# The residual addition of a quantised feed-forward network moves from VectorE to GpSimd

## The chip, the core and the metric

The kernel runs on one core of a Trainium2 chip. The core has a matrix engine (TensorE, PE in the profile, with its weight loads as PEld), an engine for elementwise work and reductions (VectorE, DVE), one for activation functions (ScalarE, ACT), a programmable one (GpSimd, POOL) and one that here only issues transfers (SyncE, SP). Each engine takes its instructions in program order, and semaphores order the engines among themselves. The metric is the device time of one execution in microseconds, the median of several runs.

## The reference

Two layers act on 16 images of 16x16 pixels with 192 channels, that is 4096 tokens. The change lies in the second of the four sub-layers, the quantised feed-forward network with its residual, and its result feeds the layer norm of the attention:

```python
x = x + L0_conv(ln(x))                        # low-rank convolution with gated experts
t = tokens(x)
t = t + L0_ffn(ln(t))                         # the quantised network: this "+" is what the change moves
x = image(t)
x = x + L1_attention(ln(x))                   # 12 heads of 16, relative positions; needs mean and variance of t
x = x + L1_moe(ln(x))                         # one shared and three routed experts

def L0_ffn(t):                                # 192 -> 768 -> 192
    a1, a2 = alpha_a1.mean(), alpha_a2.mean()
    xq  = round(clip(t / a1, -8, 7))
    wq1 = round(clip(w1 / alpha_w1[:, None], -8, 7))
    h   = gelu(xq @ wq1.T * alpha_w1 * a1 + b1)       # exact gelu, then clipped to +-10
    hq  = round(clip(h / a2, -8, 7))
    wq2 = round(clip(w2 / alpha_w2[:, None], -8, 7))
    return hq @ wq2.T * alpha_w2 * a2 + b2
```

## The kernel before

The tokens stay in one tile `x` of the on-chip memory SBUF, as 32 tiles of 128 tokens, 4 bytes a value. A chunk is 4 of them (512 tokens), so there are 8 chunks. The program is written by hand, one instruction stream for each engine, with semaphores (`then_inc`, `wait_ge`) between them; nothing is reordered, so what stands in a stream is what that engine does next.

The quantised network runs from about 85 to 148 us. `ffn_step(n, ...)` is written once for each engine and handles chunk n in a pipeline over chunks: while chunk n's hidden values are made, the output of chunk n-1 is finished, chunk n+1 is quantised, and chunk n-2 gets its statistics for the layer norm of the attention. Steps 2 to 5 are in a hardware loop of two steps a round on each engine.

On VectorE a step is, in this order (L numbers are lines of the kernel before):

- `rounded` and `clipped` (L965, L972) quantise the next chunk's normalised values from `xqf` over `xqb` to `xq`;
- `next_statistics(n - 2)` (L1009, L1011) takes the sums of chunk n-2 after the wait for its residual (`f_res`, named f_residual in the listings), and `next_moments(n - 2)` (L1018, L1020) makes mean and variance from them, after the wait for `n_steps` (n_norm_steps), which says that GpSimd is done with the first three of its operations on the chunk before;
- `hidden_low(n, 0)`, `hidden_high(n, u, 0)` (L985, L991) clip the first half of the hidden values, already rounded by ScalarE, into `hq`;
- `scaled_output(n - 1)` (L998, twice) scales the matrix product of chunk n-1 from PSUM, the accumulator memory, into the SBUF tile `ys`, and counts `f_ys` (f_yscaled) after each half;
- `hidden_round(n)` (L978) scales the second half of the hidden values in place for rounding;
- `ffn_residual(n - 1)` (L1004) adds `ys` to `x`, one instruction of 128x768 values, both operands in SBUF;
- `hidden_low(n, 1)` and `hidden_high(n, u, 1)` (L985, L991) clip the second half, after which TensorE may start chunk n's output.

ScalarE's step (L1407 to L1429) normalises chunk n+1 into `xqf`, applies six gelus (L1424), rounds the first half of the hidden values (L1429) and copies the transposed chunk for TensorE (L1413). Its fourth gelu waits until VectorE has read the second half of the chunk before in `hidden_low(n, 1)`.

On GpSimd `next_norm(n)` (L686 to L694) makes scale and shift of the layer norm from the mean and variance of chunk n: six operations on 128x4 values or fewer, one of them a power (L688). Six chunks pass through its loop. Behind the loop GpSimd sets ones in the value tile (L700), makes a low part of the projection's weights (L723), adds the projection's bias to chunks 0 and 1 (`add_proj_b`, L707) and reorders queries for the attention (`turn_queries`, L718, eight copies).

The last chunk's output is finished by `ffn_tail`, inside the first round of `inputs`, which makes queries, keys and values. SyncE waits for all eight residuals (`FFN_DONE` on `f_res`) before it loads constant rows of keys into `ka`, a tile that shares memory with the network's; then it writes the first queries and keys out (`write_heads`), and ScalarE may refill the tile `qk` only when that has landed (`qk_out`).

Of the kernel before, what the change touches and what calls it, by code (L numbers as in the profile page):

```python
# [5 lines left out]
ALU = mybir.AluOpType  # L6
# [20 lines left out]
CT = 4  # L27
CN = CT * P
CHUNKS = TILES // CT
# [83 lines left out]
def past(engine, semaphore, count):  # L113

    if not isinstance(count, int) or count > 0:
        engine.wait_ge(semaphore, count)
# [18 lines left out]
def build(nc, a, out, qk_rows):  # L135
    ctx = ExitStack()
    with ctx:
# [7 lines left out]
        x = sb("x", [P, TILES, C])  # L145
# [136 lines left out]
        ys = ffn("ys", [P, CT, C])  # L282
# [282 lines left out]
        def _(gp):  # L565
# [116 lines left out]
            def next_norm(n, u):  # L682
# [10 lines left out]
                gp.tensor_tensor(ln_rstd[:, ts], ln_tmp[:, u, 1, :], ones[:, 0:CT], ALU.mult)  # L693
                gp.tensor_tensor(ln_shift[:, ts], ln_tmp[:, u, 2, :], negone[:, 0:CT], ALU.mult).then_inc(n_shift, 1)  # L694

            with gp.Fori(0, CHUNKS // 2 - 1, 1) as it:
                for u in range(2):
                    next_norm(it * 2 + u, u)
            gp.wait_ge(f_hq, 2 * CHUNKS)
            gp.memset(V[:, :, :, HD:HD + 1], 1.0).then_inc(v_set, 1)  # L700
# [2 lines left out]
            def add_proj_b(n):  # L703
                past(gp, n_pb, n)
                gp.wait_ge(n_norm, n + 1)
                gp.tensor_tensor(carry_g[:, 3:4], negone[:, 0:1], negone[:, 0:1], ALU.mult)
                gp.tensor_tensor(x[:, bass.ds(n * CT, CT), :], x[:, bass.ds(n * CT, CT), :],  # L707
                                 proj_b[:, :].unsqueeze(1).broadcast_to([P, CT, C]), ALU.add).then_inc(n_pb, 1)
# [14 lines left out]
            gp.tensor_tensor(wproj[:, 1:4:2, :], projs[:, :, :], wproj[:, 0:4:2, :], ALU.subtract).then_inc(w_lo, 1)  # L723
            add_proj_b(0)
            add_proj_b(1)
            for it in range(B // QB):
                if 0 < it < B // QB - 1:
                    next_norm(it + CHUNKS - 3, 0)
                turn_queries(it, 0)
                turn_queries(it, 1)  # L730
                if it:
                    add_proj_b(2 * it)
                    add_proj_b(2 * it + 1)
# [73 lines left out]
        def _(dve):  # L807
# [184 lines left out]

            def scaled_output(n):

                for g in range(2):
                    dve.wait_ge(f_y, 2 * n + g + 1)
                    y = Z[:, g * 512:g * 512 + 2 * C].rearrange("p (t d) -> p t d", d=C)
                    dve.tensor_tensor(ys[:, 2 * g:2 * g + 2, :], y, s2[:, :].unsqueeze(1).broadcast_to([P, 2, C]),  # L998
                                      ALU.mult).then_inc(f_ys, 1)

            def ffn_residual(n):
                dve.wait_ge(f_ys, 2 * n + 2)
                ts = bass.ds(n * CT, CT)
                dve.tensor_tensor(x[:, ts, :], x[:, ts, :], ys[:, :, :], ALU.add).then_inc(f_res, 1)  # L1004

            def next_statistics(n, u):

# [15 lines left out]
            def ffn_step(n, u, before, following):  # L1023

                if following and before:
                    rounded(n + 1)
                    clipped(n + 1, 1 - u)
                if before > 1:
                    next_statistics(n - 2, u)
                    next_moments(n - 2, u)  # L1030
                hidden_low(n, 0)
                hidden_high(n, u, 0)
                if before:
                    scaled_output(n - 1)
                if not following:
                    low_parts(n_hi, 1, 0, in_T[0], n_lo)
                hidden_round(n)
                if before:
                    ffn_residual(n - 1)
                hidden_low(n, 1)  # L1040
                hidden_high(n, u, 1)

# [50 lines left out]
            def ffn_tail():  # L1093

                scaled_output(CHUNKS - 1)
                ffn_residual(CHUNKS - 1)

            def inputs(it, following, first=False):
                for u in range(2):
# [27 lines left out]
                    if first and u == 0:  # L1127
                        ffn_tail()
# [987 lines left out]
```

## Time and profile before

| what | us |
|---|---|
| median of 3 runs | 740.64 |
| lowest and highest run | 739.4, 740.67 |
| the profiled execution's own time | 740.11 |
| its span in the profile | 738.3 |
| TensorE busy | 679.0 |
| VectorE busy | 507.4 |
| ScalarE busy | 450.3 |
| GpSimd busy | 314.7 |

The profile is of one execution. The span runs from its first to its last instruction; 1.8 us of the execution's own time lie around it. Busy shares are means over stages that have different limits: over the whole span TensorE leads, in the stage of the quantised network it is not the engine that sets the pace.

### The profile page before, as it was taken

What the parts mean: (1) busy time and instruction counts of PE and PEld (TensorE: products, weight loads), DVE (VectorE), ACT (ScalarE), POOL (GpSimd) and SP (SyncE); (2) the same over time, 40 slices, a digit from 0 to 9 for tenths busy, and PEclk for the clock granted to TensorE, in tenths of its full rate; (3) what the DMA queues carried; (4) which work ended last, traced back from release to release, by engine and by line L of the source; (5) the groups of instructions that cost most, each with busy time, mean ns of one, the idle gap of its engine ahead of it and who ended that gap; (6) DMA issues with size and microseconds to landing.
All of it is one profiled execution on the core that took longest, in us unless ns stands there. A gap on an engine that the chain in (4) does not pass through costs nothing.

```text
span 738.3 us, 17428 instructions
## 1 busy us (share of the span) xinstructions
PE 679.0 (92%) x6083; PEld 441.2 (60%) x6083; DVE 507.4 (69%) x1254; ACT 450.3 (61%) x812; POOL 314.7 (43%) x420
## 2 busy tenths in 40 slices
PE   7999777698987999999999999999999999999997
PEld 4777444476666566666666556555555555565654
DVE  6889699978888788888887454645554555455443
ACT  6765799967754767777777644445454545454442
POOL 6537336474765243542430133434343333434332
PEclk9898799999998999999999999999999999999999
DMA  8500000035478344453440000000000000000000
GB/s 235 143 2 1 0 1 0 0 77 208 157 246 252 99 135 118 135 129 100 128 123 17 1 1 1 23 1 24 1 21 0 21 0 21 0 11 10 0 23 22
DMA packets 58250, 45.92 MB, mean 62 GB/s; under 512 B 6415, under 2 KB 50255, under 8 KB 58195
## 3 DMA queue, kind: packets, MB, share of 16 engines
q1 hardware_dynamic: 56380, 40.99, 19.4%
q0 software_dynamic: 1824, 4.33, 2.0%
q8 instruction: 27, 0.44, 0.3%
q14 instruction: 19, 0.16, 0.1%
HBM read 28.40 MB, written 15.73 MB: 60 GB/s over the span
## 4 chain that ended last, share of the span: by engine, by line
PE 57%; DVE 19%; ACT 7%; issue 7%; DMA 5%; POOL 3%; SPq 1%; DVEq 1%; ACTq 0%; POOLq 0%
PE S L1962 12%; PE Z L1994 8%; PE S L1994 6%; PE Z L1877 4%; PE T L1780 4%; DMA qa<-negm 3%; PE S L1865 3%; PE S L1753 2%; DVE xn L1189 2%; DVE mx L1077 2%; POOL turned L718 2%; PE Z L1753 2%; PE S L1650 2%; PE Z L1865 1%; PE S L1888 1%
## 5 line engine op out<-in xcount | busy, mean ns | idle before, releaser
L794 POOL TENSOR_TENSOR hl<-hf,hh 128x512 f16<-128x512 f32 x96 | 111.0, 1156 | 207.0 <-ACT hh L1564 207.0
L1077 DVE TENSOR_REDUCE mx<-T 128x2 f32<-128x512 f32 x192 | 125.2, 689 | 23.8 <-PE T L1780 23.2
L1564 ACT ACTIVATE hh<-hf 128x512 f16<-128x512 f32 x96 | 60.5, 630 | 81.5 <-DVE hf L1280 81.5
L1962 PE MATMUL S<-wdown,hh 128*128 128x192 f16 x744 | 86.9, 246 | 0.0
L1527 ACT ACTIVATE prob<-S 128x512 f32<-128x512 f32 x128 | 72.5, 593 | 22.2 <-PE S L1865 21.0
L1994 PE MATMUL S<-T,wgu 128*128 128x512 f16 x336 | 79.4, 379 | 0.2
L1994 PE MATMUL Z<-T,wgu 128*128 128x512 f16 x336 | 79.5, 379 | 0.0
L1280 DVE TENSOR_TENSOR hf<-Z,sg 128x512 f32<-128x512 f32 x48 | 33.0, 687 | 66.0 <-ACT sg L1560 65.6
L1780 PE MATMUL T<-ka,qa 112*128 112x256 f16 x384 | 75.1, 277 | 2.7 <-DVE mx L1077 1.5
L1962 PEld LDWEIGHTS S<-wdown,hh 128*128 128x128 f16 x744 | 63.1, 98 | 10.0 <-issue 5.9
L1280 DVE TENSOR_TENSOR hf<-S,sg 128x512 f32<-128x512 f32 x48 | 33.1, 690 | 50.2 <-ACT sg L1560 50.2
L1560 ACT ACTIVATE sg<-Z 128x512 f32<-128x512 f32 x48 | 28.5, 594 | 64.1 <-PE Z L1994 54.8
L1865 PE MATMUL S<-qa,ka 124*128 124x256 f16 x256 | 49.9, 278 | 5.8 <-DMA qa<-negm 5.8
L1994 PEld LDWEIGHTS S<-T,wgu 128*128 128x128 f16 x336 | 32.1, 98 | 38.1 <-DVE hf L1280 3.4
L1994 PEld LDWEIGHTS Z<-T,wgu 128*128 128x128 f16 x336 | 30.9, 98 | 36.2 <-issue 6.4
L1877 PE MATMUL Z<-prob,Vb 128*17 128x256 f32 x768 | 51.1, 384 | 0.3 <-ACT negm L1468 0.2
L1962 PE MATMUL S<-wdown,hl 128*128 128x192 f16 x372 | 51.0, 246 | 0.0
L1271 DVE SCALAR_TENSOR_TENSOR x<-S,comb,x 128x192 f32 (+1 forms) x92 | 34.1, 413 | 23.0 <-PE S L1962 22.7
L1780 PEld LDWEIGHTS T<-ka,qa 112*128 112x128 f16 x384 | 35.2, 99 | 14.9 <-DVE mx L1077 5.7
L1688 PE MATMUL S<-xqT,wq 96*128 96x512 bf16 x96 | 27.5, 412 | 14.6 <-ACT xqT L1413 8.2
L1527 ACT ACTIVATE prob<-Z 128x512 f32<-128x512 f32 x64 | 37.8, 590 | 2.6 <-PE Z L1865 2.2
L742 POOL TENSOR_TENSOR carry_g<-negone 128x1 f32<-128x1 f32 x16 | 3.0, 185 | 83.8 <-PE Z L1877 83.6
(287 smaller groups left out, 1467.7 us busy)
## 6 DMA issues: line engine op xcount, KB each, us to landing
qk_rows<-qk SPq DMA_DIRECT2D x12, 512.0 KB, 5.0
qk_rows<-rel SPq DMA_DIRECT2D x8, 512.0 KB, 3.4
qa<-qk_rows SPq DMA_DIRECT2D x32, 128.0 KB, 2.8
qa<-qk_rows SPq DMA_DIRECT2D x16, 256.0 KB, 3.6
x<-in_x SPq DMA_DIRECT2D x8, 384.0 KB, 4.7
out<-x SPq DMA_DIRECT2D x7, 384.0 KB, 2.6
qk_rows<-rel SPq DMA_DIRECT2D x8, 256.0 KB, 4.5
qa<-qk_rows SPq DMA_DIRECT2D x32, 64.0 KB, 2.8
```

Of the source, the lines that this page charges most:

```text
L794: gp.tensor_tensor(hl[:, e % 2, m, :], hf[:, m, :], hh[:, e % 2, m, :], ALU.subtract).then_inc(h_lo, 1)
L1077: dve.tensor_reduce(mx[:, o, :, h], m_ring[h % 2].rearrange("p (t k) -> p t k", t=2), AX.X, ALU.max).then_inc(m_drained, 1)
L1271: last = dve.scalar_tensor_tensor(xv, y, comb[:, 2 * half + t, e - 1:e], xv, ALU.mult, ALU.add)
L1280: dve.tensor_tensor(hf[:, m, :], g_ring[j % 2][1], sg[:, j % 2, :], ALU.mult).then_inc(g_drained, 1)
L1527: act.activation(prob[:, i, :], s_ring[i % 3], ACT.Exp, scale=HD ** -0.5).then_inc(s_drained, 1)
L1564: act.activation(hh[:, e % 2, m, :], hf[:, m, :], ACT.Copy).then_inc(h_hi, 1)
L1753: last = pe.matmul(dst, lhsT, rhs, start=(n == 0), stop=(n == len(parts) - 1))
L1780: last = pe.matmul(m_ring[h % 2][:, qt * PX:(qt + 1) * PX], qa[0:QROWS, o, h, qt * P:(qt + 1) * P], ka[0:QROWS, o, h, :], start=True, stop ...
L1865: last = pe.matmul(s_ring[h % 3][:, kt * PX:(kt + 1) * PX], ka[0:SROWS, o, h, kt * P:(kt + 1) * P], qa[0:SROWS, o, h, :], start=True, stop ...
L1877: last = pe.matmul(z_bank[h % 4 * 2 * HD:h % 4 * 2 * HD + HD + 1, 0:PX], Vb[:, o, kt, h, :], prob[:, h, kt * PX:(kt + 1) * PX], start=(kt ...
L1962: last = pe.matmul(d_bank[half][:, t * C:(t + 1) * C], h[:, e % 2, m, tok], wdown[:, w, e, m, :], start=(k == m == 0), stop=(k == 2 and m ...
L1994: last = pe.matmul(g_ring[j % 2][k], wgu[:, w, cols], t[:, u, :], start=(fresh and i == 0), stop=(not fresh and i == 3))
```

## The change

GpSimd gets a function `ffn_residual(n)` with the same addition. It stands once ahead of GpSimd's loop (chunk 0), inside it ahead of each `next_norm` (chunks 1 to 6), and once behind the two bias additions (chunk 7). VectorE's `ffn_residual` and its two calls go. `scaled_output(n)` waits for the residual of chunk n-1, since it writes `ys` again. `next_statistics` stays where it was.

```diff
@@ -693,8 +693,15 @@
                 gp.tensor_tensor(ln_rstd[:, ts], ln_tmp[:, u, 1, :], ones[:, 0:CT], ALU.mult)
                 gp.tensor_tensor(ln_shift[:, ts], ln_tmp[:, u, 2, :], negone[:, 0:CT], ALU.mult).then_inc(n_shift, 1)
 
+            def ffn_residual(n):
+                gp.wait_ge(f_ys, 2 * n + 2)
+                ts = bass.ds(n * CT, CT)
+                gp.tensor_tensor(x[:, ts, :], x[:, ts, :], ys[:, :, :], ALU.add).then_inc(f_res, 1)
+
+            ffn_residual(0)
             with gp.Fori(0, CHUNKS // 2 - 1, 1) as it:
                 for u in range(2):
+                    ffn_residual(it * 2 + u + 1)
                     next_norm(it * 2 + u, u)
             gp.wait_ge(f_hq, 2 * CHUNKS)
             gp.memset(V[:, :, :, HD:HD + 1], 1.0).then_inc(v_set, 1)
@@ -723,6 +730,7 @@
             gp.tensor_tensor(wproj[:, 1:4:2, :], projs[:, :, :], wproj[:, 0:4:2, :], ALU.subtract).then_inc(w_lo, 1)
             add_proj_b(0)
             add_proj_b(1)
+            ffn_residual(CHUNKS - 1)
             for it in range(B // QB):
                 if 0 < it < B // QB - 1:
                     next_norm(it + CHUNKS - 3, 0)
@@ -992,16 +1000,12 @@
 
             def scaled_output(n):
 
+                past(dve, f_res, n)
                 for g in range(2):
                     dve.wait_ge(f_y, 2 * n + g + 1)
                     y = Z[:, g * 512:g * 512 + 2 * C].rearrange("p (t d) -> p t d", d=C)
                     dve.tensor_tensor(ys[:, 2 * g:2 * g + 2, :], y, s2[:, :].unsqueeze(1).broadcast_to([P, 2, C]),
                                       ALU.mult).then_inc(f_ys, 1)
-
-            def ffn_residual(n):
-                dve.wait_ge(f_ys, 2 * n + 2)
-                ts = bass.ds(n * CT, CT)
-                dve.tensor_tensor(x[:, ts, :], x[:, ts, :], ys[:, :, :], ALU.add).then_inc(f_res, 1)
 
             def next_statistics(n, u):
 
@@ -1035,8 +1039,6 @@
                 if not following:
                     low_parts(n_hi, 1, 0, in_T[0], n_lo)
                 hidden_round(n)
-                if before:
-                    ffn_residual(n - 1)
                 hidden_low(n, 1)
                 hidden_high(n, u, 1)
 
@@ -1093,7 +1095,6 @@
             def ffn_tail():
 
                 scaled_output(CHUNKS - 1)
-                ffn_residual(CHUNKS - 1)
 
             def inputs(it, following, first=False):
```

VectorE's stream in the network's loop, before: from the scaled output of chunk n-1 (`ys`) over `hidden_round` (L978, `hid`) to the second half's clips (L985, L991).

```order
L998 TENSOR_TENSOR ys<-Z,s 128x384 [waits f_y]
L977 REGISTER_ALU
L978 TENSOR_SCALAR hid<-hid,act 128x1536 [waits f_gelu]
L1004 ISA [waits f_yscaled]
L1004 TENSOR_TENSOR x<-x,ys 128x768
L985 TENSOR_SCALAR hqa<-hid,qlim 128x1536 [waits f_hround1,f_hq]
L990 REGISTER_ALU
L991 TENSOR_SCALAR hq<-hqa,qlim 128x1536 [waits f_hlow]
```

The same stretch of VectorE's stream in the changed kernel, whose line numbers are 8 higher here:

```order
L1005 ISA [waits f_residual]
L1007 TENSOR_TENSOR ys<-Z,s 128x384 [waits f_y]
L985 REGISTER_ALU
L986 TENSOR_SCALAR hid<-hid,act 128x1536 [waits f_gelu]
L993 TENSOR_SCALAR hqa<-hid,qlim 128x1536 [waits f_hround1,f_hq]
L998 REGISTER_ALU
L999 TENSOR_SCALAR hq<-hqa,qlim 128x1536 [waits f_hlow]
```

The addition is gone from between `hidden_round` and the second `hidden_low`, which now follow each other, and a wait for the last chunk's residual stands ahead of the scaled output.

GpSimd's stream from its loop's first operation in the changed kernel, where before the loop held only the rows from `ln_tmp<-ln_mv,eps` on (`ln_mv` is a chunk's mean and variance):

```order
L699 ISA [waits f_yscaled]
L699 TENSOR_TENSOR x<-x,ys 128x768
L686 TENSOR_TENSOR ln_tmp<-ln_mv,eps 128x4 [waits n_mv]
L687 ISA
L688 TENSOR_TENSOR ln_tmp<-ln_tmp,neghalf 128x4 [waits n_norm_steps]
L689 REGISTER_ALU
L690 TENSOR_TENSOR ln_tmp<-ln_tmp,ln_mv 128x4 [waits n_norm_steps]
L691 REGISTER_ALU
L692 TENSOR_TENSOR carry_g<-negone 128x1 [waits n_norm_steps]
```

Each norm now stands behind an addition of the chunk one later. GpSimd's stream behind the loop, before:

```order
L700 MEMSET V 128x384 [waits f_hq]
L723 TENSOR_TENSOR wproj<-projs,wproj 128x2x192 [waits rel_proj_high,late_weights_loaded]
L706 TENSOR_TENSOR carry_g<-negone 128x1 [waits n_norm,n_proj_b_added]
L707 TENSOR_TENSOR x<-x,proj_b 128x768
L718 COPY turned<-qk 128x512 [waits in_drained]
```

and in the changed kernel:

```order
L707 MEMSET V 128x384 [waits f_hq]
L730 TENSOR_TENSOR wproj<-projs,wproj 128x2x192 [waits rel_proj_high,late_weights_loaded]
L713 TENSOR_TENSOR carry_g<-negone 128x1 [waits n_norm,n_proj_b_added]
L714 TENSOR_TENSOR x<-x,proj_b 128x768
L699 TENSOR_TENSOR x<-x,ys 128x768 [waits f_yscaled]
L725 COPY turned<-qk 128x512 [waits in_drained]
```

The last chunk's addition now stands ahead of the reordering of the queries, which waits behind it.

## Rows read from the trace of the kernel before

**Rows 1.** Windows, one a step of the network: busy time and count by engine.

```profile
core 0: us, PE busy (x) PEld busy (x) DVE busy (x) ACT busy (x) POOL busy (x), PEclk, DMA share, GB/s
95.78:104.23 8.45, 6.04 (x48) 3.63 (x48) 8.10 (x21) 8.45 (x14) 3.91 (x4) 1.00 0.01 2
129.55:137.84 8.29, 5.90 (x49) 3.65 (x48) 8.07 (x22) 8.19 (x13) 5.11 (x7) 1.00 0.00 0
```

**Rows 2.** Waits, 90 to 150 us: VectorE's waits for another engine.

```profile
DVE hqa L985 <- ACT hid L1429: 3.6, 2, 3.3
```

**Rows 3.** Timeline of one step, VectorE alone: start, duration, engine, line, operation.

```profile
109.93 1.02 DVE L998 TENSOR_TENSOR ys<-Z,s 128x384 f32<-128x384 f32 x2
110.86 1.01 DVE L978 TENSOR_SCALAR hid<-hid,act 128x1536 f32<-128x1536 f32 x1
111.79 0.96 DVE L1004 TENSOR_TENSOR x<-x,ys 128x768 f32 x1
112.66 1.01 DVE L985 TENSOR_SCALAR hqa<-hid,qlim 128x1536 bf16<-128x1536 f32 x1
```

**Rows 4.** One line's instructions, GpSimd's bias addition of 128x768: minimum, median, maximum in ns.

```profile
L707 POOL TENSOR_TENSOR x<-x,proj_b x8: 1809/1812/1846, 150.5 to 227.6; 128x768 f32<-128x768 f32 x8
```

**Rows 5.** Timeline, 66 to 70 us: two long GpSimd operations beside VectorE's quantisation.

```profile
66.45 1.27 POOL L650 TENSOR_TENSOR wqkv<-stage,wqkv 128x576 f16<-128x576 f32 x1
67.68 1.59 POOL L650 TENSOR_TENSOR wqkv<-stage,wqkv 128x576 f16<-128x576 f32 x1
67.58 0.56 DVE L965 TENSOR_SCALAR xqb<-xqf 128x768 bf16<-128x768 f32 x1
68.17 1.31 DVE L972 TENSOR_SCALAR xq<-xqb 128x768 bf16<-128x768 bf16 x1
```

**Rows 6.** Groups by line, 95.78 to 137.84 us: busy time, mean ns of one.

```profile
L972 DVE TENSOR_SCALAR xq<-xqb 128x768 bf16<-128x768 bf16 x5 | 1.8, 361 | 0.5
```

**Rows 7.** Timeline of one step: two of GpSimd's operations and VectorE beside and after them.

```profile
109.39 0.62 DVE L991 TENSOR_SCALAR hq<-hqa,qlim 128x1536 bf16<-128x1536 bf16 x1
109.50 1.38 POOL L688 TENSOR_TENSOR ln_tmp<-ln_tmp,neghalf 128x4 f32<-128x4 f32 x1
110.96 0.97 POOL L690 TENSOR_TENSOR ln_tmp<-ln_tmp,ln_mv 128x4 f32<-128x4 f32 x1
116.52 0.06 DVE L1018 MEMSET carry<- 128x1 f32 x1 [0.17 <-DVE bnst L1011]
```

**Rows 8.** Timeline, 75 to 84 us: GpSimd's power of 8 values, twice, and VectorE.

```profile
75.01 1.64 POOL L661 TENSOR_TENSOR f_tmp<-f_tmp,neghalf 128x8 f32<-128x8 f32 x1
81.53 2.39 POOL L661 TENSOR_TENSOR f_tmp<-f_tmp,neghalf 128x8 f32<-128x8 f32 x1
81.81 1.02 DVE L978 TENSOR_SCALAR hid<-hid,act 128x1536 f32<-128x1536 f32 x1
```

**Rows 9.** Timeline, 145 to 162 us: the last two additions and what stands beside them.

```profile
145.26 1.02 DVE L978 TENSOR_SCALAR hid<-hid,act 128x1536 f32<-128x1536 f32 x1
150.14 0.75 DVE L1104 SCALAR_TENSOR_TENSOR qk<-S,qk_b,qk 128x512 f16<-128x512 f32 x1 [0.74 <-ACT qk L1481]
152.49 1.81 POOL L707 TENSOR_TENSOR x<-x,proj_b 128x768 f32<-128x768 f32 x1
155.91 1.01 DVE L998 TENSOR_TENSOR ys<-Z,s 128x384 f32<-128x384 f32 x2
156.96 1.35 DVE L1004 TENSOR_TENSOR x<-x,ys 128x768 f32<-128x768 f32 x1
158.33 3.66 SPq L416 DMA_DIRECT2D ka<-in_k_rows  x6
```

**Rows 10.** Chain of waits, 155 to 190 us: start, duration, what.

```profile
163.01 9.86 DMA qk_rows<-qk
```

**Rows 11.** Timeline, 161 to 171 us: the reordered queries and TensorE behind them.

```profile
161.10 4.32 POOL L718 COPY turned<-qk 128x512 f16<-128x512 f16 x4 [1.83 <-DVE qk L1104]
170.65 0.66 PE L1837 MATMUL S<-turned,wrel 128*128 128x64 f16 x17 [2.37 <-issue]
```

## The prediction

> **What bounds the kernel now.** I read the windows first, one a step of the network. From 95.78 to 137.84 us five steps take 42.06 us, 8.41 each; in them VectorE is busy for some 8.1 and ScalarE for 8.2 to 8.45, TensorE for 6, GpSimd for 4 to 5 [rows 1]. So VectorE and ScalarE set the pace together and the matrix engine does not, though it leads over the whole span. The waits say how close they are: between 90 and 150 us VectorE waits for ScalarE twice, 3.6 us in total, of which 3.3 are the wait at the first step and 0.3 the one at the last [rows 2]. In the steps between, it goes from one instruction into the next; the reader is to see in the timeline that `hid`, the addition and `hqa` start before, or right after, their predecessor has ended [rows 3]. What is put into VectorE's stream there moves all that follows, and what is taken out gives at most the distance to ScalarE's own work, the 8.19 us that it is busy in the last of these steps, of 8.29 [rows 1].
>
> **What goes.** Eight additions of 0.95 us (1.35 for the last). In the stream one is worth the distance of its start from the next one's, 112.66 - 111.79 = 0.87 us [rows 3]. If nothing came back, a step would be 8.41 - 0.87 = 7.54 us on VectorE, and ScalarE's 8.19 would bound it.
>
> **What comes.** The same addition on GpSimd. Its nearest row is the bias addition of the same shape, also into `x`: 1.81 us [rows 4]. GpSimd has time for it, 4 to 5 of 8.4 us being busy. The question is what VectorE does meanwhile. The addition can start when the second half of `ys` is done, at 110.95; at that time VectorE is in `hidden_round` (to 111.87), and behind it stands `hidden_low` [rows 3].
>
> The trace has this meeting once, with other names. A GpSimd operation of 1.27 us, issued at 67.68 while VectorE is in `xqb` (67.58 to 68.14), takes 1.59 us and ends at 69.27. VectorE's next instruction `xq` is issued at 68.17, takes 1.31 us [rows 5], and elsewhere 0.36 [rows 6]. So GpSimd waited for VectorE's running instruction, then went ahead of the one issued after it, and that one stood for 0.95 us. The small operations agree: a product of four values, issued at 110.96 during `hidden_round`, ends at 111.93, right behind that instruction's end, though VectorE's addition had been issued already [rows 3, 7]. The one waiting goes next.
>
> In sizes: GpSimd's operation ended 69.27 - 68.14 = 1.13 us after VectorE's, 0.14 less than it takes alone; `xq` ended 0.21 us after that, 0.15 less than it takes alone. For the new addition, counted from the end of `hidden_round`: GpSimd ends at 1.81 - 0.14 = 1.67 us, `hidden_low` at 1.67 + 1.01 - 0.15 = 2.53. Before, `hidden_low` ended at 113.67 - 111.87 = 1.80 [rows 3]. So VectorE loses 0.73 us a step: it no longer spends 0.87 on the addition, but stands about 1.5 for it. This is the term that I take. Bounds from both sides: if the wait is only the fraction that `xq` showed, 0.95 of 1.27, it is 1.36 us, and the step loses 0.04 + 1.36 + 1.01 - 1.80 = 0.61; if GpSimd holds VectorE for its whole 1.81, 1.06. If VectorE never waits, `hidden_low` ends at 0.04 + 1.01 = 1.05, a gain of 0.75 that ScalarE cuts to 8.41 - 8.19 = 0.22. I take 0.73, since the row it is from has the same kinds of instructions in the same order.
>
> The Trainium skill's page "SBUF — State Buffer", section "Who interferes with whom", has the rule behind this: GpSimd's ports are a pair that VectorE uses too in its two-port modes, the one that issues first holds it for the whole instruction, and the other blocks fully. It speaks against the change, and rows 5 agree. By the rule alone `hidden_low` would stand for GpSimd's whole 1.81 us, the upper bound above; by the rows about 1.5.
>
> **How often.** The additions of chunks 0 to 5 stand in steps 1 to 6, each ahead of a `hidden_low` on which ScalarE's fourth gelu of the next step and VectorE's own next step depend: 6 x 0.73 = 4.4 us. VectorE's 0.3 us of waiting for ScalarE at the last step does not absorb it, as that gelu moves along.
>
> Chunk 6's addition meets other work. Behind `ys` VectorE runs two subtractions from PSUM of 0.7 us each, then `hidden_round` at 145.26 [rows 9]. The addition would run from 144.0 to 145.8, 1.81 us, and hold `hidden_round` for about 0.4, while its own 0.87 are gone; and VectorE idles for 0.74 us at 150.14 anyway [rows 9]. Cost nothing.
>
> **GpSimd's norms** now stand behind an addition, and `next_moments` waits for the third operation of the norm before. From the end of `hidden_round`: addition to 1.67, first operation behind `hidden_low` at about 2.6, the power behind `hidden_high` (2.57 + 0.62 = 3.19) and 0.87 more, as in rows 7 (110.88 - 110.01), so 4.1, the third within 0.97, so 5.1. `next_moments` stood at 116.52 - 111.87 = 4.65 and comes at 5.38. No stall; 0.3 us are to spare, and more where the third operation meets the statistics. The power itself takes no port while it computes: it spanned 2.39 us beside VectorE and 1.64 alone, and the `hidden_round` inside that span took its usual 1.02 [rows 8].
>
> **The tail.** Chunk 7's scaled output ends at 156.92. VectorE's addition ended at 158.31; SyncE, waiting for it, issued `ka` loads from 158.33 for 3.66 us [rows 9], and the writes of the queries behind them land at 172.87, where ScalarE waits to refill `qk` [rows 10]. GpSimd is free from 154.30 [rows 9] and adds from 157.0 to 158.8 (all eight bias additions, in this same stage, take 1.81 to 1.85 whatever VectorE does [rows 4]): 0.5 us later for SyncE, and so for that chain. VectorE's 1.35 us freed there wait for the same writes. The eight copies for the queries now stand behind the addition and end at 158.85 + 2 x 4.32 = 167.5 instead of 165.42 [rows 11]; TensorE, which used the last of them, then stood for 2.37 us from 168.28 on [rows 11]. I take this delay as hidden there, since the writes decide; uncovered it is 2.1 us in place of 0.5. Freed work on VectorE can at best make the tail cost nothing.
>
> **Sum.** 4.4 + 0.5 = 4.9 us on the profiled execution's 740.11 (span 738.3 and 1.8 around it) gives 745.0; the median of the runs is 0.5 higher, so I predict 745.5 us. Bounds: 6 x 0.61 + 0 = 3.7 and 6 x 1.06 + 2.1 = 8.5, that is 744.3 to 749.1.
>
> **Rivals.**
>
> *The ports do not meet, and ScalarE bounds.* If GpSimd gets its turn only in VectorE's statistics, behind all its clips and roundings, VectorE's step falls to 7.5 us and ScalarE's 8.19 decides: 5 x 0.22 = 1.1 us gained, 0.5 lost or nothing lost in the tail: 739.5 to 740.0, not slower. For it: the small operations cost VectorE nothing that a row shows. Against it: rows 5, where a long one does. It decides once GpSimd's wait covers both `hidden_low` and `hidden_high`. The Trainium skill, page "Perfetto Trace Analysis", section "Optimizing Scalar/DVE Operations", says that offloading to GpSimd may make sense when VectorE is saturated, and adds that the shared port may spoil it.
>
> *Part of a wait only.* GpSimd holds VectorE for no more than what the addition cost, about 0.85 us: then a step is what it was, and the tail's 0.5 is left: 741.1. For it: GpSimd's spans are rough. Against it: `xq` stood 0.95 for an operation of 1.27, and this one is 1.81.
>
> *The norms hold VectorE too.* If the power held the ports through its computing, about 0.87 us, the quantising instructions that now meet it would stand as well, and the third operation would come too late for `next_moments`: 6 x (0.73 + 0.87) + 0.5 = 10.1 us, 750.7. For it: the power now falls beside `xqb` and `xq`, before it fell beside `ys` from PSUM. Against it: rows 8.
>
> **How the numbers follow.** The forecast has 0.78, the norms' rival 0.06, the partial wait 0.07 (half of it within 0.2%, half just above), the missing meeting 0.09 (half within, half faster). 0.2%, 1.5 us, is about what a measurement of this kernel can tell from no change. Slower then has 0.87, same 0.08, faster 0.05. The forecast's own range is 744.3 to 749.1. For 8 in 10 I reach to 742.5, for a wait between the partial one and the forecast, and to 749.5.
>
> **What would show it.** In the changed kernel's profile the `hidden_low` behind `hidden_round` would take about 2.5 us in six places and 1.0 elsewhere, GpSimd's addition about 2.6 us from issue to end, of which 0.85 is waiting; windows a step long would be about 9.1 us, VectorE busy throughout (its blocked time counts as busy), ScalarE with 0.7 to 1 us of waiting for `hidden_low`. The `ka` loads would start 0.5 us later than the shift of the rest. I am wrong if those instructions keep their 1.0 us, if the steps are 8.2 us, or if `next_moments` waits for GpSimd.

## The result: 746.04 us, slower by 0.65%

The median of ten runs of the changed kernel is 746.04 us (742.14 to 750.06); ten runs of the kernel before beside them had 740.67 (738.55 to 744.98). The ratio is 1.0065, with a 95% interval of 1.0034 to 1.0096. Predicted were 745.5 us, range 742.5 to 749.5. The profiled execution of the changed kernel took 743.01 us, only 2.9 more than that of before; what became of the rest of the ratio's 4.8 us in this execution is told below.

The head of its page: GpSimd busy for 322.1 us, VectorE for 509.1, though eight additions have left it.

```profile
span 741.2 us, 17437 instructions
PE 679.3 (92%) x6083; PEld 443.0 (60%) x6083; DVE 509.1 (69%) x1246; ACT 451.2 (61%) x812; POOL 322.1 (43%) x428
```

VectorE and GpSimd in one step, from the timeline, to be held against [rows 3] (line numbers are 8 higher: L993 is `hidden_low`, L986 `hidden_round`, L999 `hidden_high`, L1007 the scaled output; L699 is the new addition):

```profile
102.11 1.01 DVE L1007 TENSOR_TENSOR ys<-Z,s 128x384 f32<-128x384 f32 x2
103.04 1.01 DVE L986 TENSOR_SCALAR hid<-hid,act 128x1536 f32<-128x1536 f32 x1
104.16 2.37 DVE L993 TENSOR_SCALAR hqa<-hid,qlim 128x1536 bf16<-128x1536 f32 x1
106.57 0.62 DVE L999 TENSOR_SCALAR hq<-hqa,qlim 128x1536 bf16<-128x1536 bf16 x1
...
103.34 2.38 POOL L699 TENSOR_TENSOR x<-x,ys 128x768 f32 x1 [6.75 <-DVE ys L1007]
```

GpSimd's addition is issued at 103.34, while `hidden_round` runs to 104.05, and ends at 105.72. `hidden_low`, issued at 104.16, takes 2.37 us instead of 1.01: it stands for 1.36 us, and ends 0.81 us behind GpSimd's addition. This is so in all six places (2.37 or 2.38 us); the other `hidden_low` of each step keeps its 1.0. `hidden_low` ends 2.48 us after `hidden_round`, before 1.80 [rows 3].

What it does to a step, and to the whole network, is seen in the windows (time, then busy time of PE, PEld, DVE, ACT, POOL with instruction counts, then the granted clock). First a step early and a step late, which answer to [rows 1], then the network, counted here from VectorE's first `hidden_low` of step 1 to the first `T` subtraction (L1089 before, L1091 here), which follows chunk 6's scaled output:

```profile
95.03:104.16 9.13, 6.57 (x51) 3.67 (x49) 8.68 (x20) 8.88 (x14) 2.38 (x2) 1.00 0.01 2
132.00:141.29 9.29, 7.48 (x49) 5.22 (x48) 8.73 (x20) 8.58 (x13) 5.44 (x8) 0.82 0.00 0
91.39:148.66 57.27, 41.23 (x313) 26.61 (x310) 53.84 (x117) 52.58 (x78) 29.68 (x36) 0.94 0.00 1
```

The same stretch of the kernel before:

```profile
91.47:143.85 52.38, 38.43 (x313) 23.84 (x310) 50.28 (x123) 52.12 (x78) 27.95 (x36) 1.00 0.00 1
```

Five steps take 46.26 us (from the `hidden_low` at 95.03 to that at 141.29) instead of 42.06, and the network 57.27 instead of 52.38: 4.89 us. ScalarE has the same work in both, 52.1 and 52.6 us, but before it filled the stretch and now it waits. The waits between 90 and 150 us show for whom (us in total, times, longest; a selection):

```profile
ACT hid L1425 <- DVE hqa L993: 4.6, 6, 1.1
DVE hqa L993 <- ACT hid L1430: 3.3, 1, 3.3
DVE ys L1007 <- PE Z L1702: 0.2, 1, 0.2
DVE ln_mv L1024 <- POOL ln_tmp L690: 0.2, 1, 0.2
```

ScalarE's fourth gelu waits six times for `hidden_low`, 0.77 us in the mean. VectorE's wait at the first step is that of [rows 2]. The third row is VectorE waiting 0.23 us, at 139.69, for a product of TensorE, of which more below. The last row is a small one that had been ruled out: `next_moments` waits for GpSimd's norm once, 0.23 us, at 145.61.

Behind the network, from the timeline of TensorE, VectorE, GpSimd, SyncE and ScalarE and from the chain (its row is the DMA), against [rows 9 to 11]:

```profile
150.18 3.40 PE L1754 MATMUL S<-T,wqkv 128*128 128x512 f16 x15 [2.45 <-DVE T L1093]
157.96 1.15 DVE L1121 TENSOR_TENSOR V<-S,v_b 128x192 f32<-128x192 f32 x4
160.12 1.81 POOL L699 TENSOR_TENSOR x<-x,ys 128x768 f32<-128x768 f32 x1 [0.68 <-DVE ys L1007]
161.96 3.66 SPq L416 DMA_DIRECT2D ka<-in_k_rows  x6
166.64 9.20 DMA qk_rows<-qk
175.94 1.27 ACT L1482 ACTIVATE qk<-S,qk_b 128x512 f16<-128x512 f32 x2 [1.80 <-DMA qk_rows<-qk]
178.85 0.67 ACT L1482 ACTIVATE qk<-S,qk_b 128x512 f16<-128x512 f32 x1
```

TensorE's 15 products take 3.40 us here; in the kernel before the same 15 took 5.08. From the `T` subtraction to the additions of `V` it is 157.96 - 148.66 = 9.30 us against 10.99 before (143.85 to 154.84). So of the 4.89 us 1.69 are given back, 1.68 of them by these products, and 3.20 are left; the span is 2.9 longer, since 0.08 are gained ahead of the network and 0.22 behind these additions. What moved is the stretch at a lower granted clock. Windows of the kernel before, the clock being the third figure from the end:

```profile
100.00:140.00 40.00, 28.11 (x216) 16.15 (x214) 38.67 (x93) 39.74 (x60) 25.61 (x30) 1.00 0.00 0
140.00:150.00 10.00, 7.54 (x47) 4.46 (x45) 8.89 (x19) 6.94 (x12) 3.54 (x8) 0.83 0.00 0
```

and of the changed one:

```profile
120.00:140.00 20.00, 15.38 (x99) 10.37 (x100) 18.84 (x42) 18.38 (x28) 10.89 (x14) 0.83 0.00 0
140.00:150.00 10.00, 5.96 (x47) 3.77 (x45) 9.43 (x20) 9.13 (x16) 6.40 (x8) 1.00 0.00 1
```

The means over 10 or 20 us hide the two levels. In the kernel before the granted clock is 0.50, which is the level of 1.2 GHz, from 146 to 149 us, on these products, and 1.00, 2.4 GHz, ahead of them and behind. In the changed kernel it is 0.50 from 126 to 128 and from 136 to 138 us and 1.00 on the products; TensorE had stood for 2.5 us ahead of them in both. The changed kernel's low stretches lie in steps that wait for VectorE, but in one of them TensorE comes late all the same: from 136.00 on, two groups of six products for the scaled output (L1702) take 1.17 and 1.10 us, where the kernel before has 0.66, and VectorE waits for the later one. From the start of the scaled output to that of `hidden_round` this step needs 1.26 us instead of 0.93. e3_half (below), whose clock is 1.00 from 128 to 137 us, has no such wait. So 0.33 of the 4.89 us go with TensorE's clock, not with the addition. What decides where the low stretches lie was not settled (see the last experiment). The ratio, 0.0065 x 740.6 = 4.8 us, fits the network's 4.89, but its interval runs from 2.5 to 7.1 us and holds the 2.9 of this execution too.

### The profile page after: what moved, and what is told of

Read it like the earlier page. It is cut to its first block, busy times and chain, and to the rows that moved or that the text cites. A ratio compares the mean times of both kernels' runs of the same rounds, so it can differ in the third digit from the quotient of the medians.

```text
span 741.2 us, 17437 instructions
## 1 busy us (share of the span) xinstructions
PE 679.3 (92%) x6083; PEld 443.0 (60%) x6083; DVE 509.1 (69%) x1246; ACT 451.2 (61%) x812; POOL 322.1 (43%) x428
## 4 chain that ended last, share of the span: by engine, by line
PE 57%; DVE 21%; issue 6%; ACT 6%; DMA 5%; POOL 3%; SPq 1%; DVEq 1%; POOLq 0%; ACTq 0%
PE S L1963 12%; PE Z L1995 8%; PE S L1995 6%; PE Z L1878 4%; PE T L1781 4%; DMA qa<-negm 4%; PE S L1866 3%; DVE hqa L993 3%; PE S L1754 2%; DVE xn L1190 2%; DVE mx L1079 2%; POOL turned L725 2%; PE Z L1754 2%; PE S L1651 2%; PE S L1889 1%
## 5 line engine op out<-in xcount | busy, mean ns | idle before, releaser
L1561 ACT ACTIVATE sg<-S 128x512 f32<-128x512 f32 x48 | 28.5, 594 | 16.3 <-PE S L2001 11.1
```

What stands on the lines that cost most here:

```text
L1561: act.activation(sg[:, j % 2, :], g_ring[j % 2][0], ACT.Silu).then_inc(g_silu, 1)
```

## The experiments

Of each kernel the first number to look at is its step: the distance from the second `hidden_low` of step 1 to that of step 6, divided by five. The clock ahead of the network and behind it does not enter there; the clock within it enters little (the 0.33 us above are 0.07 a step in the changed kernel, and e1_again and e6_tail have the same wait).

| kernel | a step, us | network, us | ratio to before (95%) |
|---|---|---|---|
| before | 8.41 | 52.38 | 1 |
| changed | 9.25 | 57.27 | 1.0065 (1.0034 to 1.0096) |
| e1_again | 9.25 | 57.27 | 1.0066 (1.0041 to 1.0090) |
| e2_none | 8.04 | 52.13 | 0.9971 (0.9946 to 0.9996) |
| e3_half | 8.37 | 52.20 | 0.9980 (0.9957 to 1.0003) |
| e4_order | 9.89 | 61.97 | 1.0132 (1.0096 to 1.0168) |
| e5_border | 9.70 | 61.57 | 1.0123 (1.0082 to 1.0164) |
| e6_tail | 9.28 | 57.41 | 1.0057 (1.0029 to 1.0085) |
| e7_mixed | 8.63 | 55.06 | 1.0010 (0.9981 to 1.0040) |
| e8_split | 8.90 | 56.46 | 1.0032 (1.0016 to 1.0049) |
| e9_beside | 8.13 | 52.13 | 1.0004 (0.9975 to 1.0033) |
| e10_before | 8.40 | 52.59 | (one run) |

The network column holds more of it: VectorE's waits for TensorE in the first or last part of the network are 1.07 us in e2_none, 0.67 and 1.12 in e7_mixed, 1.15 in e8_split, 0.68 in e9_beside and 1.12 in e4_order and e5_border, with a granted clock of 0.61 to 0.77 in the 2 to 3 us ahead of each.

The theory: GpSimd's addition and VectorE's clips and roundings exclude each other, the one that waits goes next, and so `hidden_low` stands for most of the addition. The rivals: it is the order of the statistics, or the norms; or the loss lies in the tail; or the clock.

### e1_again: the changed kernel once more

> The changed kernel once more, for what its profile shows apart from the change: the first had six waits of hidden_low (2.37 us each) worth 4.8 us at the end of the network's steps, but only 2.9 us at the end of the span, since TensorE's first products behind the network ran at full clock there (15 in about 3.4 us) and at a lower one in the kernel before (5.08 us). Theory: the six waits of 2.37 us and steps of 9.1 to 9.4 us come back the same; TensorE's clock in the stretches of low use differs from run to run, and with it the time by a few us. Rival: the change itself sets the clock; then 15 products take 3.4 us again, and the clock of every window is as in the first profile. Time ratio 1.005 to 1.008.

745.67 us; again six `hidden_low` of 2.37 or 2.38 us, and again the 15 products at 3.40 (at 150.33). The loss is the same within the intervals.

### e2_none and e3_half: no addition, half an addition

```diff
-                gp.tensor_tensor(x[:, ts, :], x[:, ts, :], ys[:, :, :], ALU.add).then_inc(f_res, 1)
+                gp.tensor_tensor(carry_g[:, 0:1], negone[:, 0:1], negone[:, 0:1], ALU.mult).then_inc(f_res, 1)
```

is e2_none, and e3_half is

```diff
-                ts = bass.ds(n * CT, CT)
-                gp.tensor_tensor(x[:, ts, :], x[:, ts, :], ys[:, :, :], ALU.add).then_inc(f_res, 1)
+                ts = bass.ds(n * CT, CT // 2)
+                gp.tensor_tensor(x[:, ts, :], x[:, ts, :], ys[:, 0:CT // 2, :], ALU.add).then_inc(f_res, 1)
```

> The changed kernel with GpSimd's addition replaced by a product of one value a partition (the residual of the quantised network is left out); all waits and counts stay. Theory (GpSimd's long operation holds the ports): hidden_low behind hidden_round takes 1.0 us, not 2.37, VectorE's step would be 7.5 us and ScalarE bounds it at 8.2; the end of the six steps 1 us ahead of the kernel before; time ratio 0.996 to 1.0. Rival (the semaphores' handover or the added wait ahead of ys costs the time, not the addition): hidden_low or ys keeps a wait and the steps stay at 9.1 us, ratio 1.006.

> GpSimd adds only two of a chunk's four tiles, 128x384 (half of the residual is left out). By the row of its slope the operation alone takes about 0.93 us. Theory (held for the operation's length): hidden_low behind hidden_round ends 0.79 + 0.86 = 1.65 us behind it, that is it takes about 1.5 us; steps of 8.2 to 8.4 us, ratio 0.998 to 1.001. Rival (a handover of fixed price): hidden_low stays at 2.3 us and the steps at 9.1.

The `hidden_low` of one step in e2_none, and how busy its network is:

```profile
105.34 1.02 DVE L993 TENSOR_SCALAR hqa<-hid,qlim 128x1536 bf16<-128x1536 f32 x1
...
92.77:144.90 52.13, 40.26 (x314) 25.99 (x311) 45.94 (x117) 51.95 (x78) 20.24 (x36) 0.94 0.00 1
```

The same `hidden_low` in e3_half, with GpSimd's half addition:

```profile
103.35 1.56 DVE L993 TENSOR_SCALAR hqa<-hid,qlim 128x1536 bf16<-128x1536 f32 x1
...
102.53 1.57 POOL L699 TENSOR_TENSOR x<-x,ys 128x384 f32 x1 [6.75 <-DVE ys L1007]
```

The stretch of `hidden_low` goes with the length of GpSimd's operation: nothing for one value a partition, 1.56 - 1.01 = 0.55 us for 384, 2.37 - 1.01 = 1.36 for 768. Semaphores, order and norms are the same in all three, so none of these is the cause of the stand. Both executions share something else with the changed kernel: ahead of the moments VectorE idles for 0.53 and 0.28 us in one step each, where the kernel before has 0.17. That is 0.47 us which comes with the changed program and not with the addition. The second reading is the window: without any addition VectorE is busy for 45.9 us, 4.3 less than in the kernel before, and the network is only 0.25 us shorter. ScalarE is busy for 51.95 of its 52.13 us. It was the bound before as well, with 52.12 of 52.38. The ratio of e2_none, 0.9971, has an interval of 0.3 to 4.0 us gained; that more than the network's 0.25 is gained is not shown.

### e4_order and e5_border: statistics beside the addition, and the control

```diff
-                if before > 1:
-                    next_statistics(n - 2, u)
-                    next_moments(n - 2, u)
                 hidden_low(n, 0)
                 hidden_high(n, u, 0)
                 if before:
                     scaled_output(n - 1)
+                if before > 1:
+                    next_statistics(n - 2, u)
+                    next_moments(n - 2, u)
```

In e4_order this is done to the changed kernel, in e5_border to the kernel before.

> The changed kernel with VectorE's statistics and moments of the older chunk moved from ahead of the first hidden_low to behind the scaled output, so that 1.6 us of work that keeps off the ports stands where GpSimd's addition starts. Theory: the addition runs beside the statistics, hidden_round behind them is held for 0.1 to 0.3 us, hidden_low takes 1.0; VectorE's step needs 7.7 us, ScalarE bounds it at 8.2 to 8.3; ratio 0.997 to 1.001. Rival (GpSimd's addition costs VectorE the same wherever it stands): one or more of statistics, moments, hidden_round or hidden_low grow by 1.4 us together, steps 9.1, ratio 1.006.

> The kernel before (VectorE still does the addition) with next_statistics and next_moments moved behind scaled_output, as e4_order moved them in the kernel after. Theory A, the loss of e4_order came from the place of the statistics alone: there they lie in the loop of hidden_low, ScalarE's gelu and rounding, the first hidden_low and ys, where VectorE stands for ScalarE; then this kernel loses too, with steps of about 9.9 us or more (8.45 in the kernel before), VectorE waiting about 0.9 us for ScalarE's rounding in each, ratio 1.010 to 1.018. Rival B, the loss of e4_order came from the addition on GpSimd (statistics and addition side by side): steps stay at 8.4 to 8.6 us here, ratio 1.000.

e4_order missed its forecast of the time by far, while its ports behaved as the theory says. One of its steps:

```profile
105.22 0.36 DVE L1015 BATCH_NORM_STATS2 bnst<-x 128x6 f32 x1
105.49 0.86 DVE L1015 BATCH_NORM_STATS2 bnst<-x 128x6 f32 x3
106.81 1.31 DVE L986 TENSOR_SCALAR hid<-hid,act 128x1536 f32<-128x1536 f32 x1
108.23 1.04 DVE L993 TENSOR_SCALAR hqa<-hid,qlim 128x1536 bf16<-128x1536 f32 x1
111.82 1.02 DVE L993 TENSOR_SCALAR hqa<-hid,qlim 128x1536 bf16<-128x1536 f32 x1 [0.96 <-ACT hid L1430]
...
105.50 1.81 POOL L699 TENSOR_TENSOR x<-x,ys 128x768 f32 x1 [6.91 <-DVE ys L1007]
```

The addition takes 1.81 us beside the statistics, and `hidden_low` is back at 1.04 in five of six places; in step 1, which has no statistics yet, it is still 2.37. But VectorE now waits 0.9 us a step for ScalarE, in four steps 0.3 to 0.7 us for TensorE's product as well, and a step is 9.9 us. The control shows the same without any addition on GpSimd, with steps of 9.7 us where 9.9 were expected:

```profile
106.66 1.01 DVE L985 TENSOR_SCALAR hqa<-hid,qlim 128x1536 bf16<-128x1536 f32 x1
110.23 1.02 DVE L985 TENSOR_SCALAR hqa<-hid,qlim 128x1536 bf16<-128x1536 f32 x1 [0.96 <-ACT hid L1429]
```

So the loss of both comes with the place of the statistics: ahead of the first `hidden_low` they run while ScalarE makes its gelus and its rounding, behind it they lie in the loop from `hidden_low` over ScalarE to the next one.

### e6_tail: chunk 7's addition given back to VectorE

```diff
-            ffn_residual(CHUNKS - 1)
...
                 scaled_output(CHUNKS - 1)
+                dve.wait_ge(f_ys, 2 * CHUNKS)
+                dve.tensor_tensor(x[:, (CHUNKS - 1) * CT:CHUNKS * CT, :], x[:, (CHUNKS - 1) * CT:CHUNKS * CT, :],
+                                  ys[:, :, :], ALU.add).then_inc(f_res, 1)
```

> The kernel after with the addition of chunk 7 given back to VectorE, the first seven stay with GpSimd. Theory A, the term of the tail: SyncE's ka loads start 0.5 us earlier against the V additions ahead of them (3.5 us behind the first of those four instead of 4.0), the end comes 0.3 to 0.6 us earlier, ratio to before 1.006. Rival B, the tail's delay is hidden: the ka loads come earlier but the end does not, ratio as the kernel after, 1.0066. The times can hardly tell these apart, the trace can. The six hidden_low stay at 2.37 us, the steps at 9.1 to 9.5.

```profile
158.03 1.15 DVE L1123 TENSOR_TENSOR V<-S,v_b 128x192 f32<-128x192 f32 x4
161.40 3.66 SPq L416 DMA_DIRECT2D ka<-in_k_rows  x6
175.52 0.69 ACT L1484 ACTIVATE qk<-S,qk_b 128x512 f16<-128x512 f32 x1 [0.48 <-PE S L1756]
178.94 0.67 ACT L1484 ACTIVATE qk<-S,qk_b 128x512 f16<-128x512 f32 x1
```

The `ka` loads stand 3.37 us behind the first addition of `V`, in the changed kernel 4.00, before 3.49. ScalarE's third refill of `qk`, the one at 178.94, stands 20.91 us behind it, in the changed kernel 20.89 (157.96 to 178.85), before 21.04. So the later loads cost nothing that is seen at this place, as rival B has it. Two traces can tell no more than that: e1_again, the same program as the changed kernel, has 20.54 us there. On the way the delay can be followed. In the changed kernel the first refill waits 1.80 us for the writes and stands 17.98 us behind the first `V` addition; in e6_tail it no longer waits for them but for TensorE, and stands at 17.49. Two refills later the two are level. Against the kernel before (18.13) the changed one is not late at all, since its writes land 9.20 us after their issue, before 9.86 [rows 10], in e1_again 8.85; why was not found. The profiled execution of e6_tail ends 1.0 us ahead of the changed kernel's, but at 230 us, at the last of GpSimd's bias additions, the two are still level (230.42 and 230.39), so that this is not the tail either.

### e7_mixed and e8_split: the addition in halves

GpSimd's function in e8_split (the waits on `f_res` elsewhere count two for a chunk):

```diff
-                gp.wait_ge(f_ys, 2 * n + 2)
-                ts = bass.ds(n * CT, CT)
-                gp.tensor_tensor(x[:, ts, :], x[:, ts, :], ys[:, :, :], ALU.add).then_inc(f_res, 1)
+                for g in range(2):
+                    gp.wait_ge(f_ys, 2 * n + g + 1)
+                    ts = bass.ds(n * CT + 2 * g, 2)
+                    gp.tensor_tensor(x[:, ts, :], x[:, ts, :], ys[:, 2 * g:2 * g + 2, :], ALU.add).then_inc(f_res, 1)
```

In e7_mixed GpSimd has the half g = 0 alone. VectorE adds the other half behind `hidden_round`, where the whole addition stood before, and all of chunk 7.

> GpSimd adds the first half of chunks 0 to 6 (128x384) as soon as the first half of ys is there, that is beside VectorE's second ys, which reads PSUM; VectorE adds the second half behind hidden_round, and all of chunk 7. Theory A, GpSimd holds VectorE's instructions between SBUF operands only, and from its own start: it runs from the end of the first ys for 0.93 us, holds hidden_round for 0.3 to 0.4 us (1.3 to 1.4 us from issue to end), hidden_low keeps its 1.0 us, VectorE's half addition takes about 0.5: steps about 8.3 to 8.4 us, ratio 0.998 to 1.000. Rival B, the second ys is held too or GpSimd waits behind it: GpSimd's half then meets hidden_round as the whole did hidden_low, steps 8.7 or more, ratio 1.002 or more.

> The kernel after with GpSimd's addition cut into two halves of 128x384, each waiting for its own half of ys alone. Theory A: the first half runs beside the second ys and holds hidden_round for 0.3 to 0.4 us, the second waits for hidden_round and holds hidden_low for 0.55 us as in e3_half (1.56 us); together 0.9 where VectorE's own addition was worth 0.87: steps 8.4 to 8.6 us, ratio 0.999 to 1.003. Rival B, the halves go one behind the other after hidden_round: hidden_low 2.4 us or more, steps 9.1 or more, ratio 1.0066 as the kernel after.

One step of e7_mixed:

```profile
106.79 1.01 DVE L1006 TENSOR_TENSOR ys<-Z,s 128x384 f32<-128x384 f32 x2
107.72 1.64 DVE L985 TENSOR_SCALAR hid<-hid,act 128x1536 f32<-128x1536 f32 x1
109.28 0.54 DVE L1012 TENSOR_TENSOR x<-x,ys 128x384 f32 x1
109.75 1.01 DVE L992 TENSOR_SCALAR hqa<-hid,qlim 128x1536 bf16<-128x1536 f32 x1
...
107.55 0.99 POOL L699 TENSOR_TENSOR x<-x,ys 128x384 f32 x1 [7.93 <-DVE ys L1006]
```

and one of e8_split:

```profile
111.52 1.01 DVE L1008 TENSOR_TENSOR ys<-Z,s 128x384 f32<-128x384 f32 x2
112.45 1.63 DVE L987 TENSOR_SCALAR hid<-hid,act 128x1536 f32<-128x1536 f32 x1
114.19 1.57 DVE L994 TENSOR_SCALAR hqa<-hid,qlim 128x1536 bf16<-128x1536 f32 x1
```

The first half runs beside the second `ys` from PSUM and holds the instruction behind that, `hidden_round`, for 0.4 to 0.63 us (expected 0.3 to 0.4; here 0.63 and 0.62, 0.43 in every second step of e7_mixed); the second half holds `hidden_low` for 0.55, as in e3_half. The mechanism of theory A holds in both, the first half's price was too low: in the step shown the half starts at 107.55 and the second scaled output ends at 107.80, so that only 0.25 us of it run beside that. Steps of 8.63 and 8.90 us (forecast 8.3 to 8.4 and 8.4 to 8.6) are 1.3 and 2.9 us more over six steps, 0.2 and 0.4%, as the ratios have it within their intervals; the networks are 2.7 and 4.1 us longer, the difference being in large part the waits for TensorE named under the table. Cutting the addition up spreads the stand, it does not remove it.

### e9_beside: the addition where VectorE has statistics to do

```diff
-            def ffn_residual(n):
+            def ffn_residual(n, gate, count):
+                gp.wait_ge(gate, count)
                 gp.wait_ge(f_ys, 2 * n + 2)
...
-                    next_statistics(n - 2, u)
-                    next_moments(n - 2, u)
+                    next_statistics(n - 3, 1 - u)
+                    next_moments(n - 3, 1 - u)
```

For chunks 0 to 4 `gate` is `f_xq` and `count` is n + 4, which says that VectorE has clipped the input of chunk n + 3; chunks 5 and 6 wait for `f_hq` and `f_ys`. The statistics of chunk 5 and its norm stand behind the network, and chunk 7 is added by VectorE.

> GpSimd does the additions of chunks 0 to 6, each held back until VectorE has clipped the input of the step after next, so that it runs beside the statistics; the statistics of a chunk come one step later for that (those of chunk 5 behind the network), and VectorE adds chunk 7. Theory A, GpSimd holds only VectorE's clips, roundings and additions between SBUF operands, not the statistics: addition 1.81 us with nothing held, every hidden_low 1.0 us, hidden_round 1.0, VectorE's step falls to 7.6 and ScalarE's 8.0 to 8.2 us bounds; six steps gain about 0.25 each, some 1 us is lost where statistics of chunks 4 and 5 are added in the last step and behind it: ratio 0.996 to 1.000. Rival B, the statistics are held as the clips were, or the hidden_low behind them: statistics or that hidden_low 0.5 to 1.4 us longer, steps 8.4 to 9.1, ratio 1.001 to 1.006.

```profile
110.84 0.86 DVE L1020 BATCH_NORM_STATS2 bnst<-x 128x6 f32<-128x192 f32 x3
112.40 1.18 DVE L998 TENSOR_SCALAR hqa<-hid,qlim 128x1536 bf16<-128x1536 f32 x1 [0.29 <-ACT hid L1443]
116.20 1.04 DVE L998 TENSOR_SCALAR hqa<-hid,qlim 128x1536 bf16<-128x1536 f32 x1
...
110.95 1.82 POOL L700 TENSOR_TENSOR x<-x,ys 128x768 f32 x1 [6.35 <-DVE xq L985]
95.67:147.80 52.13, 39.70 (x314) 25.79 (x311) 45.38 (x107) 51.95 (x78) 31.71 (x36) 0.95 0.00 1
```

The addition takes 1.82 us, the statistics their usual 0.86 for three, and only the `hidden_low` behind them is held, by 0.05 to 0.2 us. In those steps VectorE waits 0.3 us or more for ScalarE anyway. All the work is there, no more than that is left of the stand of 1.36 us, and a step is 8.13 us. Yet the network is as long as in e2_none, 52.13 us, ScalarE being busy for 51.95 of it, and the ratio, 1.0004, cannot be told from 1. With ScalarE's work as it is, moving the addition can bring this stage no further; e9_beside is better than the changed kernel and not measurably better or worse than the kernel before.

### e10_before: the kernel before once more

> The kernel before once more, for its profile. If the place of the low granted clock belongs to the kernel's pattern, it stands again at 0.83 between 140 and 150 us and at 1.00 from 120 to 140, and TensorE's first 15 products behind the network take 5.08 us; if it falls by chance, somewhere else, and these products take 3.40 as in the kernel after.

The expectation holds for the products, by half for the place. The products take 5.08 us again, with the low stretch around them now from 150 to 160 us, and this execution had others ahead of the network (windows, then timeline):

```profile
40.00:60.00 20.00, 20.00 (x98) 16.31 (x97) 12.99 (x39) 12.09 (x20) 6.29 (x2) 0.78 0.01 2
150.00:160.00 10.00, 9.91 (x73) 6.95 (x74) 8.05 (x14) 5.06 (x10) 6.41 (x7) 0.83 0.01 2
...
95.98 1.02 DVE L985 TENSOR_SCALAR hqa<-hid,qlim 128x1536 bf16<-128x1536 f32 x1 [3.27 <-ACT hid L1429]
150.09 5.08 PE L1753 MATMUL S<-T,wqkv 128*128 128x512 f16 x15 [2.47 <-DVE T L1091]
```

Its network starts at 95.98 us instead of 91.47 and its span is 743.8 instead of 738.3, while the network itself is nearly the same, 52.59 and 52.38 us. Counted from the network's start the low stretch on the products is in the same place: the products start 53.91 us behind it in one execution and 54.11 in the other, TensorE has stood for 2.46 and 2.47 us before, and the clock falls to 0.50 within 1.2 us of their start. What differs lies ahead of the network, where 4.5 of the 5.5 us arise: from 10 to 20 us the clock is 0.66 here and 1.00 in the first execution, from 40 to 60 us 0.78 and 1.00. That the clock is what cost these 4.5 us is argued from the windows, no run tests it.

The five profiles whose step is 9.2 us or more (the changed kernel, e1_again, e6_tail, e4_order, e5_border) show the products at 3.40 us, those whose step is about 8.4 us or less at 5.08 (e9_beside at 4.74); between them stand e7_mixed with 3.40 and e8_split with 5.08. So it may be that slower steps move the low stretch off the products; what decides its place was not settled.

## Why the prediction was right, and where it was not

**The stand of `hidden_low`: right.** Predicted were about 2.5 us in six places, measured 2.37; GpSimd ends 1.67 us after `hidden_round`, as in the sum, and `hidden_low` 2.48 instead of 2.53, so a step loses 0.68 where 0.73 stood. The stand itself, 1.36 us, is what the lower bound had; the step loses more than that bound's 0.61, as `hidden_low` is issued 0.11 us behind `hidden_round` and not 0.04. e2_none and e3_half show that it is GpSimd's operation and its length, e9_beside that it is the meeting with this kind of instruction. The evidence was one meeting of two other instructions in another stage [rows 5], so that it came this close is in part luck. The Trainium skill, page "SBUF — State Buffer", section "Who interferes with whom", lets the one that issues first, GpSimd or a VectorE instruction in a two-port mode, hold the shared ports for its whole instruction, and says that a VectorE instruction with at most one SBUF input outside the two-port modes does not contend. The trace agrees with the second in e7_mixed and e9_beside (scaled outputs from PSUM 1.01 us for two, statistics 0.86 for three, GpSimd's operations 0.99 and 1.82). With the first it agrees but for the end: the held instruction ends 0.8 us after GpSimd's, 0.2 less than it takes alone. The stand is 1.36 us for an addition of 1.81: counted back from the addition's end, 0.25 us of it are over when `hidden_low` is issued, and 0.2 are saved at the end.

**How often: right, with terms missing.** Six times 0.68 is 4.1 us, where 4.4 stood. The network lost 4.89. The remaining 0.8 us can be placed: the five steps from 95.03 us on lose 0.68, 1.03, 0.69, 0.80 and 1.00 us, and the three larger ones hold 0.36 and 0.11 us more of idling ahead of the moments and the 0.33 us of the scaled output that came late from TensorE. The first two come with the program (e2_none and e3_half have them too), their cause was not found; the third comes from TensorE's clock. None of them is in the prediction.

**The norms: wrong in one step.** That `next_moments` waits for GpSimd was one of the prediction's signs of being wrong, and it does so once, for 0.23 us. The step "No stall; 0.3 us are to spare" put the moments 5.38 us behind `hidden_round`, with the quantising between. The last step has no next chunk to quantise, so they come 4.43 us behind it (141.18 to 145.61), and the norm's third operation ends at 4.29. In the sum it is not seen: the `hidden_low` behind the moments waits for ScalarE either way, 0.35 us in the kernel before and 0.15 in e1_again.

**The tail: wrong, by the whole of its 0.5 us.** The loads of `ka` came 0.51 us later against the `V` additions, as predicted, but the step "0.5 us later for SyncE, and so for that chain" failed: the landing of the writes was taken as fixed, and it was 0.66 us shorter, so that the first refill came 0.15 us earlier against `V` than before. e6_tail takes the delay away, and the third refill stands where it stood. That the copies for the queries are hidden was right: they end 12.44 us behind the first `V` addition (170.40) instead of 10.58, TensorE waits 2.36 us for them, and yet its next 15 products start 15.39 us behind it, before 16.30. That chunk 6's addition costs nothing was right as far as it is seen: 1.81 us, with `hidden_round` behind it at 1.49.

**What bounds: half right.** "VectorE and ScalarE set the pace together" is what the windows of single steps suggest [rows 1]; the window over the network says more: ScalarE busy for 52.12 of 52.38 us. The rival without a meeting was priced at a gain of 1.1 us by its steps; e9_beside, which makes it real, gains 0.25 us in the network, since the first and the last step give back what the steps between gain.

**The sum.** 4.9 us were predicted: 4.4 for the network and 0.5 for the tail. Measured were 4.1 for the six stands, 0.8 of other terms in the network, and nothing for the tail. That the total fits so well is luck: 0.3 and 0.5 too much and 0.8 missing cancel. The profiled execution's 2.9 is smaller mainly by the products at the full clock.

## What to carry to other kernels

Before an operation is taken off a busy engine, look over the whole stage whether another engine is busy all of it: here ScalarE was, for 52.12 of 52.38 us, and no relief of VectorE could bring this stage more than 0.3. When GpSimd takes over an operation on SBUF, its price is not its own time but the instruction that VectorE has next when it starts: in these runs clips and roundings stood, statistics and scaled outputs from PSUM did not. And where two executions of one kernel differ by more than the change, compare a stretch that the change governs, not the span, and look there too for waits that the clock makes.

## What was not expected of the hardware

- Two executions of one program, the kernel before, differ by 5.5 us of span, more than the whole effect. TensorE's low stretch on the 15 products is in both (0.50, the level of 1.2 GHz, for some 3 us), 54 us behind the network's start. Ahead of the network the clock differs (0.78 and 1.00 from 40 to 60 us), and 4.5 of the 5.5 us arise there.
- GpSimd's norms, started in the shade of the addition, did not hold VectorE: the power (1.39 to 1.5 us behind the additions) ran beside `hidden_high` and the roundings, which kept their 0.62, 0.55 and 0.36 us.
